# Expert stage and combine stage put into one program, with a buffer for every graph's results

## The chip, the cores and the metric

The kernel runs on one core of one Trainium2 chip. The core has five engines that run their own instruction streams and meet only at semaphores: TensorE (PE, with its weight loads shown apart as PEld), VectorE (DVE), ScalarE (ACT), GpSimd (POOL) and SyncE (SP), which here only issues DMA transfers. Sixteen DMA engines move the data. The metric is the device time of one execution in microseconds; less is better. A change of 0.5% is 5.3 us.

## The reference, cut to what matters

The kernel computes one transformer layer over 16 graphs of 512 nodes with 128 features: attention with a learned adjacency, then a mixture of 8 experts of which each token uses 2. The part that the change touches is the end of the second half:

```
probs = softmax(flat @ router_w.T)
topk_probs, topk_idx = top_k(probs, 2)
topk_probs = topk_probs / (sum(topk_probs) + 1e-09)
gates = einsum('nk,nke->ne', topk_probs, one_hot(topk_idx, 8))
h = silu(einsum('nc,ehc->neh', flat, w1)) * einsum('nc,ehc->neh', flat, w3)
y = einsum('neh,ech->nec', h, w2)
out = einsum('ne,nec->nc', gates, y)
x = x + out
```

## The kernel before, in words

The kernel is three programs one after the other. Each is a block (`nc.Block()`), and at the end of a block every engine drains its own pipeline and all five meet at a barrier before any goes on.

The first block holds the projections and the attention (`stage_projections`, `stage_attention`). For every graph it also norms the rows, picks two experts for each token, and scatters the token's row twice into a DRAM buffer `rows_by_expert`, sorted by expert. The residual `x` of all graphs stays in the on-chip tile `m.x`. Two other large tiles of this block matter here: `m.v` (the values of all graphs, 128 partitions by 16 graphs by 512 floats) and `m.ex` (a ring of exponentials, 128 by 8 by 2 by 512 floats).

The second block is `stage_experts` (L1161). It walks over 72 blocks of 256 rows (`N_BLOCKS`). SP loads a block's rows and its expert's weights (L1313 to L1337), PE turns the rows (L1344), computes both hidden projections in split precision (L1355) and the output projection (L1368), ACT applies the silu (L1391) and copies the output rows into `yr` (L1397), and DVE splits, multiplies (L1296) and computes the DRAM row of every output row (`dest`). POOL then scatters the 256 output rows in two indirect DMAs (L1239) into the DRAM buffer `outs_by_choice`: first choice of token n to row n, second choice to row n + TOKENS. `act1`, `hid`, two of the four `w13` buffers and `w2` lie inside `m.ex` here. After its last step DVE computes the gates of all tokens (L1300 to L1306). POOL, which is the last to finish, waits until all scatters have landed (L1243 and L1244), and the block ends.

The third block is `stage_combine` (L1404). It goes over the 16 graphs with four buffers (`DEEP = 4`). For each graph b, in this order:

- SP loads the rows of the first and of the second choice, 256 KB each, into `got[:, q, 0]` and `got[:, q, 1]` (L1432), with q = b mod 4.
- ACT waits for both loads (L1459) and multiplies the first by its gate, in four instructions of 128x128 (L1460), in place.
- DVE waits for ACT (L1468) and adds the gated second choice, in four instructions of 128x128 (L1470), in place.
- POOL waits for DVE (L1479) and for the buffer's last store (L1481), and adds the residual in one instruction of 128x512 (L1482) into `res[:, q]`.
- SP waits for POOL (L1437) and stores the 256 KB result (L1438).

SP's order is written out: the loads of graphs 0 to 3 first, then in a loop "store graph b, load graph b + 4", then the last four stores:

```
for q in range(DEEP):
    load(q, q)
with sp.Fori(0, GRAPHS // DEEP - 1) as i:
    for q in range(DEEP):
        b = DEEP * i + q
        store(b, q)

        load(b + DEEP, q)
```

So the load of graph b + 4 is issued only after graph b has been combined, and there are never more than about four graphs between a load and its store. All engines run this block as a loop over i with the graph number in a register.

Of the kernel before, what the change touches and what calls it, by code (L numbers as in the profile page):

```python
# [29 lines left out]
P = 128  # L30
# [27 lines left out]
DEEP = 4  # L58
# [59 lines left out]
def place(nc, ctx):  # L118
# [44 lines left out]
    m.ident_ready = sem("ident_ready")  # L163
    return m
# [996 lines left out]
def stage_experts(nc, m, w13_d, w2_d, rows_d, outs_d):  # L1161

    with ExitStack() as ctx:
        def sb(name, shape, dt=F32):
            return ctx.enter_context(nc.sbuf_tensor(name, shape, dt))

        def sem(name):
            return ctx.enter_context(nc.semaphore(name))

        NB = N_BLOCKS  # L1170
        xT = sb("block_T", [P, 2, BLOCK])

        xT_parts = sb("block_T_parts", [P, 2, 2, BLOCK], F32R)
        w13_parts = sb("w13_parts", [P, 2, 2, 2 * FT * P], F32R)
        flat = m.ex[:, :, :, :].rearrange("p s h c -> p (s h c)")
        size = 2 * FT * P

        def part(n, shape, names, **sizes):
            return flat[:, n * size:(n + shape) * size].rearrange(f"p ({names}) -> p {names}", **sizes)
        m.w13 += [part(4 + q - EARLY, 1, "a t h", a=2, t=FT) for q in range(EARLY, DEEP)]  # L1180
        w13 = m.w13
        xr = m.xr = sb("block_rows", [P, DEEP, SUB, WIDE])
        w2 = m.w2 = part(6, 2, "q t c", q=DEEP, t=FT)
        rows_loaded = [sem(f"block_rows_loaded{q}") for q in range(DEEP)]
        act1 = part(0, 2, "u t c", u=2, t=FT)
        hid = part(2, 2, "u t c", u=2, t=FT)
        yr = sb("block_out", [P, DEEP, SUB, HID])
        second = sb("offset_if_second", [P, DEEP, SUB])
        odd_empty = sb("offset_if_empty", [P, DEEP, SUB])
        token_ready = sem("token_added")  # L1190
        dest = sb("row_of_result", [P, DEEP, SUB], mybir.dt.uint32)

        xT_psum, xT_ready, h_psum, act_ready, hid_ready, y_psum, y_ready = (sem(n) for n in (
            "block_turned", "block_T_ready", "h_ready", "silu_ready", "hidden_ready", "y_summed", "y_ready"))
        w_high, x_high, x_split = (sem(n) for n in (
            "weights_high", "rows_high", "rows_split"))
        off_ready, dest_ready, gate_steps = sem("offset_ready"), sem("dest_ready"), sem("gate_steps")
        tsum = sb("top_sum", [P, 2, GRAPHS * TILES])
        y_out = [sem(f"block_stored{q}") for q in range(DEEP)]

        H = [m.psum[:, 0:FT, :], m.psum[:, FT:2 * FT, :]]
        XT, Y = m.psum[:, 6, :], m.psum[:, 7, :]

        def every_block(step):

            def walk(eng):
                with eng.Fori(0, NB // DEEP) as i:
                    for q in range(DEEP):
                        step(DEEP * i + q, i, q)
            return walk  # L1210

        def staggered(step):


            def walk(eng):
                step(0, 0, 0)
                with eng.Fori(0, NB // DEEP - 1) as i:
                    for c in range(1, DEEP + 1):
                        step(DEEP * i + c, i + c // DEEP, c % DEEP)
                for j in range(NB - DEEP + 1, NB + 1):  # L1220
                    step(j, j // DEEP, j % DEEP)
            return walk

        def is_int(j, *values):
            return isinstance(j, int) and j in values

        with nc.Block() as block:
            @block.gpsimd
            def _(pool):
                def step(j, r, q):  # L1230

                    if q >= 2:
                        wait_alone(pool, m, y_out[q - 2], 16 * SUB * (r + 1))
                    else:
                        wait_alone(pool, m, y_out[q + 2], 16 * SUB * r)
                    wait_alone(pool, m, y_ready, j + 1 + 1)
                    wait_alone(pool, m, dest_ready, j + 1)
                    for t in range(SUB):
                        pool.indirect_dma_start(  # L1239
                            outs_d[:, :], bass.IndirectOffsetOnAxis(ap=dest[:, q, t:t + 1], axis=0),  # L1240
                            yr[:, q, t, :], None).then_inc(y_out[q], 16)
                every_block(step)(pool)
                for q in range(DEEP):  # L1243
                    pool.wait_ge(y_out[q], 16 * SUB * (NB // DEEP))  # L1244

            @block.vector
            def _(dve):
                dve.sem_inc(hid_ready, 2)
                dve.sem_inc(act_ready, 2)

                def split_weights(j, r, q):

                    dve.wait_ge(m.w13_loaded[q], 16 * r + 16)
                    wait_pos(dve, h_psum, j - 1)
                    high, low = w13_parts[:, q % 2, 0, :], w13_parts[:, q % 2, 1, :]
                    whole = w13[q][:, :, :, :].rearrange("p a t h -> p (a t h)")
                    dve.tensor_copy(high, whole).then_inc(w_high, 1)
                    dve.wait_ge(w_high, j + 1)
                    dve.tensor_tensor(low, whole, high.bitcast(F32), ALU.subtract)

                def split_rows(j, q):
                    dve.wait_ge(xT_ready, j + 1)
                    high, low = xT_parts[:, q % 2, 0, :], xT_parts[:, q % 2, 1, :]
                    dve.tensor_copy(high, xT[:, q % 2, :]).then_inc(x_high, 1)
                    dve.wait_ge(x_high, j + 1)
                    dve.tensor_tensor(low, xT[:, q % 2, :], high.bitcast(F32), ALU.subtract  # L1266
                                      ).then_inc(x_split, 1)

                def step(j, r, q):
                    if is_int(j, NB):  # L1270
                        return
                    nxt = (j + 1, r + (q + 1) // DEEP, (q + 1) % DEEP)
                    if not is_int(j, NB - 1):
                        split_weights(*nxt)
                        split_rows(nxt[0], nxt[2])

                    wait_pos(dve, y_out[q], 16 * SUB * r)
                    dve.wait_ge(rows_loaded[q], 16 * r + 16)
                    dve.tensor_scalar(second[:, q, :], xr[:, q, :, FIRST], m.number[:, bass.ds(j, 1)],
                                      float(TOKENS), ALU.not_equal, ALU.mult).then_inc(off_ready, 1)  # L1280
                    dve.wait_ge(off_ready, j + 1)
                    if q % 2:

                        dve.tensor_scalar(odd_empty[:, q, :], xr[:, q, :, FIRST], 0.0,
                                          float(2 * BLOCK), ALU.is_lt, ALU.mult)
                        dve.tensor_tensor(second[:, q, :], second[:, q, :], xr[:, q, :, TOKEN], ALU.add
                                          ).then_inc(token_ready, 1)
                        wait_pos(dve, token_ready, 2 * r + q // 2 + 1)
                        dve.tensor_tensor(dest[:, q, :], second[:, q, :], odd_empty[:, q, :],
                                          ALU.add).then_inc(dest_ready, 1)  # L1290
                    else:
                        dve.tensor_tensor(dest[:, q, :], second[:, q, :], xr[:, q, :, TOKEN],
                                          ALU.add).then_inc(dest_ready, 1)
                    dve.wait_ge(act_ready, j + 1 + 2)
                    wait_pos(dve, y_psum, j - 1)
                    dve.tensor_tensor(hid[:, q % 2, :, :], act1[:, q % 2, :, :],  # L1296
                                      H[q % 2][:, :, BLOCK:2 * BLOCK], ALU.mult).then_inc(hid_ready, 1)
                def gates_of_all():
                    chain = Chain(dve, gate_steps, 0)
                    chain.link(dve.tensor_reduce(tsum[:, 0, :], m.top[:, :, :], AX.X, ALU.add))  # L1300
                    chain.link(dve.scalar_tensor_tensor(tsum[:, 1, :], m.total[:, :], 1e-9, tsum[:, 0, :],
# [4 lines left out]
                                      ALU.mult)  # L1306

                split_weights(0, 0, 0)
                split_rows(0, 0)
                staggered(step)(dve)  # L1310
                gates_of_all()

# [260 lines left out]
```

## Time and profile before

| what | us |
|---|---|
| median of three runs | 1065.41 (1065.21 to 1069.03) |
| the profiled execution's own time | 1064.56 |
| its span, first to last instruction | 1062.8 |
| last scatter instruction of the expert stage ends | 1010.55 |
| first load of the combine stage issued | 1015.34 |
| combine stage, first load issued to end of span | 47.5 |

Of the profiled execution, 1.8 us lie outside the span. Times inside it are counted from its first instruction. Over the whole span PE is busy 84%, DVE 76%, POOL 64% and ACT 53%, but in the last 50 us PE has nothing to do: that share says nothing about the stage that the change touches. The stages follow one another with a barrier between, so what ends the span is read from the last stage alone: for each engine what ended its idle time, and how far apart its repeating instructions lie. A busy time of an engine includes time in which an instruction was started but held up; this is seen when the same instruction is longer at one time than at another.

### The profile page before, as it was taken

What the parts mean: (1) busy time and instruction counts of PE and PEld (TensorE: products, weight loads), DVE (VectorE), ACT (ScalarE), POOL (GpSimd) and SP (SyncE); (2) the same over time, 40 slices, a digit from 0 to 9 for tenths busy, and PEclk for the clock granted to TensorE, in tenths of its full rate; (3) what the DMA queues carried; (4) which work ended last, traced back from release to release, by engine and by line L of the source; (5) the groups of instructions that cost most, each with busy time, mean ns of one, the idle gap of its engine ahead of it and who ended that gap; (6) DMA issues with size and microseconds to landing.
All of it is one profiled execution on the core that took longest, in us unless ns stands there. A gap on an engine that the chain in (4) does not pass through costs nothing. (4 is left out here: it accounts for less than half of the span.)

```text
span 1062.8 us, 21786 instructions
## 1 busy us (share of the span) xinstructions
PE 892.1 (84%) x5634; PEld 556.6 (52%) x5634; DVE 808.3 (76%) x1791; ACT 561.7 (53%) x1181; POOL 680.7 (64%) x479
## 2 busy tenths in 40 slices
PE   5866999999989988999899989618999999999800
PEld 3542334444444443444344434218999999999800
DVE  7968768888778778777887783247888988998746
ACT  6541646777666667675767676403333333333334
POOL 4540656687788788877887888652555555555534
PEclk9995879999999999999999999758999999999955
DMA  5985122134223331323132210036777777777367
GB/s 180 331 278 183 64 77 94 52 101 111 86 61 105 90 100 55 113 88 95 60 114 85 71 61 19 25 118 197 217 215 215 223 216 213 218 221 218 124 223 255
DMA packets 76740, 148.13 MB, mean 139 GB/s; under 512 B 17312, under 2 KB 38560, under 8 KB 74656
## 3 DMA queue, kind: packets, MB, share of 16 engines
q1 hardware_dynamic: 68000, 129.73, 40.9%
q0 software_dynamic: 8704, 17.97, 4.8%
q8 instruction: 16, 0.26, 0.1%
q14 instruction: 20, 0.16, 0.1%
HBM read 106.99 MB, written 40.13 MB: 138 GB/s over the span
## 5 line engine op out<-in xcount | busy, mean ns | idle before, releaser
L690 POOL TENSOR_TENSOR weights<-weights,adj_T 128x1024 f32<-128x1024 f32 x128 | 306.2, 2415 | 124.6 <-ACT weights L796 123.3
L796 ACT ACTIVATE weights<-psum 128x512 f32<-128x512 f32 x512 | 277.7, 595 | 185.4 <-PE psum L1058 183.9
L960 DVE TENSOR_REDUCE minus_max<-psum 128x2 f32<-128x1024 f32 x256 | 307.9, 1218 | 78.4 <-PE psum L1072 76.9
L1239 POOL DMA_INDIRECT outs_by_choice<-block_out,row_of_result x144 | 158.7, 1102 | 141.7 <-issue 61.0
L1058 PE MATMUL psum<-q_stack,k_stack 50*128 50x512 f32 x512 | 163.3, 515 | 21.3 <-ACT weights L796 19.7
L1355 PE MATMUL psum<-block_T_parts,w_parts 128*128 128x256 f32 x1296 | 175.8, 290 | 4.1 <-DVE block_T_parts L1266 2.9
L1355 PEld LDWEIGHTS psum<-block_T_parts,w_parts 128*128 128x128 f32 x1296 | 160.7, 192 | 13.4 <-DVE block_T_parts L1266 8.1
L700 POOL DMA_INDIRECT rows_by_expert<-xn,row_index x128 | 136.8, 1069 | 34.5 <-issue 31.6
L1018 PE MATMUL psum<-weights,v_pad 128*32 128x512 f32 x1024 | 141.8, 627 | 16.1 <-POOL weights L690 16.0
L1058 PEld LDWEIGHTS psum<-q_stack,k_stack 50*128 50x128 f32 x512 | 63.3, 189 | 169.6 <-ACT weights L796 114.1
L1072 PE MATMUL psum<-k_stack,q_stack 48*128 48x512 f32 x512 | 130.8, 442 | 11.7 <-DVE minus_max L960 8.8
L1052 PE MATMUL psum<-log_adj_T,four_ident 128*128 128x512 f32 x384 | 124.2, 448 | 6.4 <-ACT weights L796 5.4
L1383 ACT COPY block_T<-psum 128x256 f32<-128x256 f32 x72 | 26.8, 372 | 181.5 <-PE psum L1344 174.8
L1368 PE MATMUL psum<-weights 128*128 128x128 f32 x864 | 108.4, 275 | 0.6 <-DVE weights L1296 0.6
L1368 PEld LDWEIGHTS psum<-weights 128*128 128x128 f32 x864 | 102.1, 192 | 0.8 <-DVE weights L1296 0.7
L1052 PEld LDWEIGHTS psum<-log_adj_T,four_ident 128*128 128x128 f32 x384 | 67.3, 202 | 55.8 <-ACT weights L796 44.5
L1296 DVE TENSOR_TENSOR weights<-weights,psum 128x768 f32<-128x768 f32 x72 | 68.7, 954 | 3.1 <-ACT weights L1391 2.6
L1072 PEld LDWEIGHTS psum<-k_stack,q_stack 48*128 48x128 f32 x512 | 56.8, 199 | 18.8 <-DVE minus_max L960 12.9
L1391 ACT ACTIVATE weights<-psum 128x768 f32<-128x768 f32 x72 | 58.7, 816 | 2.0 <-PE psum L1355 2.0
L1018 PEld LDWEIGHTS psum<-weights,v_pad 128*32 128x32 f32 x1024 | 20.5, 110 | 65.1 <-issue 38.5
L1470 DVE SCALAR_TENSOR_TENSOR results_of_choices<-results_of_choices,gates 128x128 f32<-128x128 f32 x64 | 28.1, 500 | 24.2 <-ACT results_of_choices L1460 24.1
L1344 PE MATMUL psum<-ident,block_rows 128*128 128x128 f32 x144 | 28.0, 277 | 20.1 <-DMA block_rows<-rows_by_expert 20.1
(143 smaller groups left out, 1062.9 us busy)
## 6 DMA issues: line engine op xcount, KB each, us to landing
qk_parts_dram<-weights SPq DMA_DIRECT2D x16, 1024.0 KB, 5.0
adj_T<-adjT SPq DMA_DIRECT2D x16, 1024.0 KB, 5.1
w_block<-w SPq DMA_DIRECT2D x36, 384.0 KB, 3.2
weights<-w SPq DMA_DIRECT2D x72, 192.0 KB, 2.6
weights<-w SPq DMA_DIRECT2D x36, 384.0 KB, 3.4
q_stack<-qk_parts_dram SPq DMA_DIRECT2D x192, 64.0 KB, 2.2
k_stack<-qk_parts_dram SPq DMA_DIRECT2D x192, 64.0 KB, 2.2
block_rows<-rows_by_expert SPq DMA_DIRECT2D x72, 130.0 KB, 3.0
```

The costliest lines, as they stand in the source:

```text
L690: pool.tensor_tensor(ex[:, s % RING, :, :], ex[:, s % RING, :, :], adj[:, u, s % HALF // 2, :].unsqueeze(1).to_broadcast([P, 2, NODES]), A ...
L700: pool.indirect_dma_start(rows_d[:, :], bass.IndirectOffsetOnAxis(ap=pos2[:, cu, t, k:k + 1], axis=0), xn[:, cu, t, :], None).then_inc(sca ...
L796: act.activation(ex[:, s % RING, h, :], ST[h], ACT.Exp, scale=DH ** -0.5).then_inc(exp_ready, 1)
L960: dve.tensor_reduce(mx[:, 2 * (1 - u) + g, col:col + HALF + 1:HALF], SM[s % 2], AX.X, ALU.max, negate=True).then_inc(max_done, 1)
L1018: last = pe.matmul(OT[32 * head:32 * head + 32, :], vp[:, vu, t, g * GROUP + head, :], ex[:, (s + j // 2) % RING, j % 2, :], start=(t == 0 ...
L1052: pe.matmul(ST[h], ident4[:, :], mask[:, u, part, kt // 2, :], start=(part == 0), stop=False)
L1058: pe.matmul(ST[h], ks[row:row + ROWS + SHIFTS, buf, pair, kt * P:(kt + 1) * P], qs[row:row + ROWS + SHIFTS, buf, pair, :], start=not maske ...
L1072: last = pe.matmul(SM[s % 2][:, h, :], qs[row:row + ROWS, buf, pair, qt * P:(qt + 1) * P], ks[row:row + ROWS, buf, pair, :], start=True, s ...
L1239: pool.indirect_dma_start(outs_d[:, :], bass.IndirectOffsetOnAxis(ap=dest[:, q, t:t + 1], axis=0), yr[:, q, t, :], None).then_inc(y_out[q] ...
L1296: dve.tensor_tensor(hid[:, q % 2, :, :], act1[:, q % 2, :, :], H[q % 2][:, :, BLOCK:2 * BLOCK], ALU.mult).then_inc(hid_ready, 1)
L1355: last = pe.matmul(H[q % 2][:, t, a * BLOCK:(a + 1) * BLOCK], w13_parts[:, q % 2, w, c:c + P], xT_parts[:, q % 2, x, :], start=(i == 0), s ...
L1368: last = pe.matmul(Y[:, t2 * P:(t2 + 1) * P], hid[:, (q - 1) % 2, t, t2 * P:(t2 + 1) * P], w2[:, (q - 1) % DEEP, t, :], start=(t == 0), st ...
```

## The change

The code of the expert stage stays as it is but is returned as five functions, one for each engine, as the attention stage already does; the combine stage is rewritten in the same form; and one block runs the experts' function and then the combine's function on each engine. The barrier between the two stages is gone, and there is one semaphore more, `gates_ready`, which DVE raises with the last instruction of `gates_of_all`. In the place of the barrier SP waits for the four `block_stored` semaphores (the scatters' landing) ahead of its first load; POOL keeps its own wait on them.

The tiles `got` and `res` and their rotation over four buffers are gone. The first choice of graph b is loaded into `m.v[:, b]`, the second into the b-th sixteenth of `m.ex`, and POOL writes the result over the first choice. As every graph has its own place, SP issues all 32 loads, graph by graph, and only then waits for results and issues the 16 stores. POOL no longer waits for an earlier store. The graph numbers are constants in the code, without loops. The sizes of all instructions and transfers are the same.

```diff
+    m.gates_ready = sem("gates_ready")
...
-def stage_experts(nc, m, w13_d, w2_d, rows_d, outs_d):
+def stage_experts(nc, ctx, m, w13_d, w2_d, rows_d, outs_d):
...
-        y_out = [sem(f"block_stored{q}") for q in range(DEEP)]
+    y_out = m.y_out = [sem(f"block_stored{q}") for q in range(DEEP)]
...
             dve.tensor_tensor(m.gates[:, :, :], m.top[:, :, :],
                               tsum[:, 0, :].unsqueeze(2).to_broadcast([P, GRAPHS * TILES, TOP]),
-                              ALU.mult)
+                              ALU.mult).then_inc(m.gates_ready, 1)
...
+    return Programs(sync, gpsimd, vector, tensor, scalar)
+
+
+def stage_combine(nc, ctx, m, outs_d, out_d):
...
+    first = m.v[:, :, :].rearrange("p b (t c) -> p b t c", c=HID)
+    other = m.ex[:, :, :, :].rearrange("p s h (t c) -> p (s h) t c", c=HID)
+    got = (first, other)
+    loaded = [sem(f"results_loaded{b}") for b in range(GRAPHS)]
+    stored = sem("stored")
+    gated, added, res_ready = sem("first_gated"), sem("choices_added"), sem("result_ready")
+
+    def sync(sp):
+        for q in range(DEEP):
+            sp.wait_ge(m.y_out[q], 16 * SUB * (N_BLOCKS // DEEP))
+        for b in range(GRAPHS):
+            for k in range(TOP):
+                row = b * NODES + k * TOKENS
+                sp.dma_start(got[k][:, b, :, :],
+                             outs_d[row:row + NODES, :].rearrange("(p t) c -> p t c", p=P)
+                             ).then_inc(loaded[b], 16)
+        for b in range(GRAPHS):
+            sp.wait_ge(res_ready, b + 1)
+            sp.dma_start(out_d[b, :, :].rearrange("(p t) c -> p t c", p=P), first[:, b, :, :]
+                         ).then_inc(stored, 16)
+        sp.wait_ge(stored, 16 * GRAPHS)
+
+    def scalar(act):
+        def step(b):
+            for t in range(TILES):
+                if t == 0:
+                    act.wait_ge(loaded[b], 32)
+                last = act.activation(first[:, b, t, :], first[:, b, t, :], ACT.Copy,
+                                      scale=m.gates[:, b * TILES + t, 0:1])
+            last.then_inc(gated, 1)
+        act.wait_ge(m.gates_ready, 1)
+        for b in range(GRAPHS):
+            step(b)
+
+    def vector(dve):
+        def step(b):
+            dve.wait_ge(gated, b + 1)
+            for t in range(TILES):
+                last = dve.scalar_tensor_tensor(other[:, b, t, :], other[:, b, t, :],
+                                                m.gates[:, b * TILES + t, 1:2],
+                                                first[:, b, t, :], ALU.mult, ALU.add)
+            last.then_inc(added, 1)
+        dve.wait_ge(m.gates_ready, 1)
+        for b in range(GRAPHS):
+            step(b)
+
+    def gpsimd(pool):
+        def step(b):
+            pool.wait_ge(added, b + 1)
+
+            pool.tensor_tensor(first[:, b, :, :], other[:, b, :, :],
+                               m.x[:, b * TILES:(b + 1) * TILES, :], ALU.add
+                               ).then_inc(res_ready, 1)
+        for b in range(GRAPHS):
+            step(b)
+
+    return Programs(sync, gpsimd, vector, None, scalar)
...
-        stage_experts(nc, m, w13, w2, rows, outs)
-        stage_combine(nc, m, outs, out)
+        with ExitStack() as inner:
+            experts = stage_experts(nc, inner, m, w13, w2, rows, outs)
+            combine = stage_combine(nc, inner, m, outs, out)
+            with nc.Block() as block:
+                @block.sync
+                def _(sp):
+                    experts.sync(sp)
+                    combine.sync(sp)
...
```

## Rows read from the trace of the kernel before

**Rows 1.** Timeline from the last scatters to the end: start, length, engine, line, operation

```profile
1006.19 0.29 DVE L1304 TENSOR_TENSOR gates<-top_probs_of_all,top_sum 128x128 f32<-128x128 f32 x1
...
1009.59 0.96 POOL L1239 DMA_INDIRECT outs_by_choice<-block_out,row_of_result  x1 [0.30 <-DMA outs_by_choice<-block_out,row_of_result]
...
1015.34 3.67 SPq L1432 DMA_DIRECT2D results_of_choices<-outs_by_choice  x8
...
1018.94 1.28 ACT L1460 ACTIVATE results_of_choices<-results_of_choices,gates 128x128 f32<-128x128 f32 x4 [11.76 <-DMA results_of_choices<-outs_by_choice]
...
1021.01 4.01 ACT L1460 ACTIVATE results_of_choices<-results_of_choices,gates 128x128 f32<-128x128 f32 x12 [0.79 <-DMA results_of_choices<-outs_by_choice]
```

**Rows 2.** Barrier after the expert stage (lines L1244, L1227): duration ns min/median/max, first and last start

```profile
L1244 POOLq EVENT_SEMAPHORE  x2: 17/30/43, 1009.3 to 1011.9; - x2
...
L1227 POOLq DRAIN  x1: 3003/3003/3003, 1012.1 to 1012.1; - x1
```

**Rows 3.** Timeline of the combine stage, POOL's residual adds: start, length

```profile
1021.91 1.26 POOL L1482 TENSOR_TENSOR result<-results_of_choices,x_all 128x512 f32<-128x512 f32 x1 [11.37 <-DVE results_of_choices L1470]
1024.30 1.45 POOL L1482 TENSOR_TENSOR result<-results_of_choices,x_all 128x512 f32<-128x512 f32 x1 [1.13 <-DVE results_of_choices L1470]
1026.35 1.26 POOL L1482 TENSOR_TENSOR result<-results_of_choices,x_all 128x512 f32<-128x512 f32 x1 [0.59 <-DVE results_of_choices L1470]
1028.46 1.26 POOL L1482 TENSOR_TENSOR result<-results_of_choices,x_all 128x512 f32<-128x512 f32 x1 [0.85 <-DVE results_of_choices L1470]
...
1046.26 1.26 POOL L1482 TENSOR_TENSOR result<-results_of_choices,x_all 128x512 f32<-128x512 f32 x1 [1.12 <-DVE results_of_choices L1470]
1048.64 1.26 POOL L1482 TENSOR_TENSOR result<-results_of_choices,x_all 128x512 f32<-128x512 f32 x1 [1.12 <-DVE results_of_choices L1470]
1051.98 1.26 POOL L1482 TENSOR_TENSOR result<-results_of_choices,x_all 128x512 f32<-128x512 f32 x1 [2.08 <-DVE results_of_choices L1470]
...
1059.00 1.26 POOL L1482 TENSOR_TENSOR result<-results_of_choices,x_all 128x512 f32<-128x512 f32 x1 [0.86 <-DVE results_of_choices L1470]
```

**Rows 4.** Who waited for whom, window 1015 to 1063: us in total, times, longest

```profile
POOL result L1482 <- DVE results_of_choices L1470: 29.0, 16, 11.4
ACT results_of_choices L1460 <- DMA results_of_choices<-outs_by_choice: 28.7, 14, 11.8
DVE results_of_choices L1470 <- ACT results_of_choices L1460: 24.1, 13, 13.9
```

**Rows 5.** Timeline of DVE's adds, each row from a window opening there: start, rest of run

```profile
1024.56 3.72 DVE L1470 SCALAR_TENSOR_TENSOR results_of_choices<-results_of_choices,gates 128x128 f32<-128x128 f32 x6
...
1025.83 2.45 DVE L1470 SCALAR_TENSOR_TENSOR results_of_choices<-results_of_choices,gates 128x128 f32<-128x128 f32 x5
...
1026.09 2.19 DVE L1470 SCALAR_TENSOR_TENSOR results_of_choices<-results_of_choices,gates 128x128 f32<-128x128 f32 x4
...
1026.35 1.93 DVE L1470 SCALAR_TENSOR_TENSOR results_of_choices<-results_of_choices,gates 128x128 f32<-128x128 f32 x3
...
1027.68 0.60 DVE L1470 SCALAR_TENSOR_TENSOR results_of_choices<-results_of_choices,gates 128x128 f32<-128x128 f32 x2
```

**Rows 6.** Line L1470 (DVE's adds): duration ns min/median/max, first and last start

```profile
L1470 DVEq FUSED_REGOPS  x64: 80/80/99, 1020.3 to 1057.0; - x64
L1470 DVE SCALAR_TENSOR_TENSOR results_of_choices<-results_of_choices,gates x64: 335/340/1405, 1020.4 to 1058.5; 128x128 f32<-128x128 f32 x64
```

**Rows 7.** Chosen windows of the end: busy us (instructions) by engine, PE clock, DMA share, GB/s

```profile
1015.34:1063.00 47.66, 0.00 (x0) 0.00 (x0) 28.11 (x64) 20.43 (x64) 20.67 (x16) 0.50 0.77 264
...
1031.00:1054.00 23.00, 0.00 (x0) 0.00 (x0) 14.97 (x36) 11.44 (x38) 11.50 (x9) 0.50 0.94 323
...
1012.20:1015.34 3.14, 0.00 (x0) 0.00 (x0) 0.00 (x0) 0.00 (x0) 0.00 (x0) 0.50 0.00 0
1015.34:1016.34 1.00, 0.00 (x0) 0.00 (x0) 0.00 (x0) 0.00 (x0) 0.00 (x0) 0.50 0.12 6
1061.00:1062.00 1.00, 0.00 (x0) 0.00 (x0) 0.00 (x0) 0.00 (x0) 0.00 (x0) 0.50 0.70 262
```

More of the change, by code:

```diff
@@ new lines, in stage_combine, with sb, sem, sync @@
+def stage_combine(nc, ctx, m, outs_d, out_d):
+    def sb(name, shape, dt=F32):
+        return ctx.enter_context(nc.sbuf_tensor(name, shape, dt))
+    def sem(name):
+        return ctx.enter_context(nc.semaphore(name))
+    first = m.v[:, :, :].rearrange("p b (t c) -> p b t c", c=HID)
[4 more added lines that the diff above has]
+    gated, added, res_ready = sem("first_gated"), sem("choices_added"), sem("result_ready")
+    def sync(sp):
+        for q in range(DEEP):
+            sp.wait_ge(m.y_out[q], 16 * SUB * (N_BLOCKS // DEEP))
[10 more added lines that the diff above has]
+        sp.wait_ge(stored, 16 * GRAPHS)
+    def scalar(act):
+        def step(b):
[8 more added lines that the diff above has]
+            step(b)
+    def vector(dve):
+        def step(b):
[8 more added lines that the diff above has]
+            step(b)
+    def gpsimd(pool):
+        def step(b):
[6 more added lines that the diff above has]
+    return Programs(sync, gpsimd, vector, None, scalar)
@@ L1523, in _ @@
                     attend.scalar(act)
-        stage_experts(nc, m, w13, w2, rows, outs)
-        stage_combine(nc, m, outs, out)
+        with ExitStack() as inner:
[6 more added lines that the diff above has]
+                    combine.sync(sp)
+                @block.gpsimd
+                def _(pool):
+                    experts.gpsimd(pool)
+                    combine.gpsimd(pool)
+                @block.vector
+                def _(dve):
+                    experts.vector(dve)
+                    combine.vector(dve)
+                @block.tensor
+                def _(pe):
+                    experts.tensor(pe)
+                @block.scalar
+                def _(act):
+                    experts.scalar(act)
+                    combine.scalar(act)
 def layout(x, adj, Wq, Wk, Wv, Wo, bo, router_w, w1, w2, w3):
```

463 lines of the change are left out of this document (191 added, 272 removed).

## The prediction

> **What bounds the kernel now.** The change leaves everything up to the last scatter as it is, so I read the end of the timeline first. The last scatter instruction of the expert stage ends at 1010.55 (1009.59 + 0.96), the first load of the combine stage is issued at 1015.34, and the gates have been there since 1006.5 [rows 1]. The lines of the barrier say what fills the gap: POOL's wait for the scatters' landing ends at 1011.9, and then its drain takes 3.00 us [rows 2]. Nobody else works in that time.
>
> Then the combine stage. In the list of waits the chain is plain: POOL waits for DVE, DVE for ACT, ACT for the loads, 24 to 29 us each [rows 4]. Read alone, this says that the loads are the bound and that having them all early frees the whole stage. The timeline of POOL's 16 adds says less. From the first to the last start they take 1059.00 - 1021.91 = 37.09 us, 15 steps of 2.47 on average; where nothing is late, the step is 2.38 (1046.26 to 1048.64), and the late ones are like the 3.34 from 1048.64 to 1051.98 [rows 3]. The 2.38 is no transfer: it is POOL's 1.26 and then 1.12 of waiting for DVE, whose four adds were started during POOL's add but did not get on. One of DVE's adds takes 0.34 in the median and 1.405 at worst [rows 6]: the long ones are those that met POOL's. The one started at 1024.56 has its successor only at 1025.83, just after POOL's 1.45 from 1024.30 is over; the others follow each other at 0.26 [rows 3, 5]. So DVE and POOL take turns, and the turn is nearly all of the step.
>
> **The handover.** Removed: the barrier with POOL's drain. SP now waits for the same four semaphores as POOL did; that wait was over at 1011.9, and with a little for the waits themselves I put the first load at 1012.05 in place of 1015.34: **3.3 us gained** [rows 1, 2]. The drain does not vanish; POOL's next drain stands at the end of the program, some 45 us after the last scatter. If it is time that POOL needs after its scatters, it is over by then; if it is a price of the instruction, it starts after the last add and runs beside the last store, which needs 2.5 us from POOL's end at 1060.26 to the end of the span at 1062.8 [rows 3]. Price 0, at worst 3.0 - 2.5 = 0.5, at best 0. The new wait of SP has nothing queued behind it but the combine's own loads. DVE's and ACT's wait for `gates_ready` costs nothing: the gates lead the first load by 5.6 us.
>
> **The ramp.** From the first load to the first ACT instruction takes 3.60 us, to POOL's first add 6.57 (1021.91 - 1015.34), and to its second another 2.39 [rows 1, 3]. Before, eight loads stood in the queue then, now up to 32, and transfers in flight side by side can delay the first. Bounds: 0 (in order), and 1.0, by the second graph, whose ACT work starts 2.07 after the first's though ACT needs only about 1.3 [rows 1]. I take 0.
>
> **The steady part.** With each graph at its own place, ACT never waits for a load if the loads come faster than the graphs are used. A graph is 0.524 MB; at the 323 GB/s that the queue held for 23 us it takes 1.62 us, less than any step [rows 7]. ACT itself needs about 1.3 (12 instructions in 4.01) [rows 1]. So DVE has always something to do, and the step is what DVE and POOL need together. This state is in the trace once, after the first four loads: POOL's starts at 1024.30, 1026.35, 1028.46, steps of 2.05 and 2.11 [rows 3]. Here DVE goes on with the next graph's adds while POOL is still being told, and one add is caught inside POOL's time: the adds at 1026.09 and 1026.35 belong to the graph after, the latter held until POOL ends, and only two are left to do, the first at 1027.68 [rows 5]. The sum checks: 1.26 + 0.07 + 3 x 0.26 = 2.11. I take **2.1** for 14 steps and 2.39 for the first: 31.8 in place of 37.09, **5.3 us gained**. Bounds: 2.0 (a little under the best step seen, since POOL's handover loses its register work) and 2.38 (nothing is gained from a DVE that is ahead).
>
> The page "SBUF — State Buffer" of the Trainium skill, section "Who interferes with whom", speaks against the 2.1: a VectorE instruction with two SBUF inputs and a GpSimd instruction that reads SBUF exclude each other for the whole instruction. Taken to the letter, it would make the steady part longer than it is now (under rival 1). The trace agrees that they exclude each other, but the 2.05 to 2.11 [rows 3] show that the adds' own lengths overlap by 0.08 and one of four is nearly free.
>
> **The stores and the end.** SP issues the 32 loads at 0.46 each (8 in 3.67 [rows 1]), so until 14.7 us after the first, 1026.8. The first results are ready by then, and their stores go behind all loads. SP has only the stores after that, so this costs nothing by itself. In bytes: 48 transfers of 262,144 bytes are 12.58 MB; the DMA engines start 0.96 us after the first issue (6 GB/s in the first 1.00 us [rows 7]), at 1013.0, and at 323 GB/s they are done at 1013.0 + 38.9 = 1051.9. POOL's last add by the sum above starts at 1012.05 + 6.57 + 31.8 = 1050.4 and ends at 1051.7: the backlog of stores is just worked off, and the last one finds a nearly free queue, as before. The end stays 3.8 us after POOL's last start. The register work that goes with the loops (0.08 before each of DVE's adds) lies inside the 0.26 between them and is priced at 0 [rows 5, 6].
>
> **The sum.** 3.3 + 5.3 = 8.6 us. The profiled execution took 1064.56, so 1055.96; the median of the runs lies 0.85 above it, so **1056.8**. PE, the attention and the experts are not touched.
>
> **Rivals.**
>
> 1. The turns stay at 2.38. For it: that is the commonest undisturbed step. Against it: in those steps ACT was late and DVE idle before its adds. Gain 3.3 + (37.09 - 15 x 2.38 = 1.4) = 4.7: 1060.7. Chance 0.14. The strictest turns, with nothing overlapped, are steps of 4 x 0.34 + 1.26 = 2.62, or 39.3 for the 15: a gain of 3.3 - 2.2 = 1.1, 1064.3; the 2.38 of now all but excludes it, chance 0.01. This last is what the Trainium skill's lock, above, would give.
>
> 2. DMA becomes the bound. For it: between 1031 and 1054 the DMA engines were already 94% busy at 323 GB/s [rows 7], while moving 0.786 MB for each graph; the forecast wants the same rate with no hole. At 300 GB/s the last byte moves at 1013.0 + 41.9 = 1054.9; before, it moved in 1061 to 1062 [rows 7] and the span ended 0.8 later, so the end is 1055.7, a gain of 7.1: 1058.3. Chance 0.20. The Trainium skill, page "DMA: Bandwidth & Descriptors", section "Queues, rings and completion order", says that each DMA engine takes a ring's descriptors in order; then the first store would move no data before the last load has, and the backlog is worked off at the end as reckoned.
>
> 3. Slower than before, by the same place: loads first and all stores behind them. If the queue with this order averages less than 12.58 MB / (1062.0 - 1013.0) = 257 GB/s, the last store lands later than before; at 240 GB/s 1013.0 + 52.4 + 0.8 = 1066.2, or 1068.8 on the median. The whole stage had 264 GB/s on average, with its holes [rows 7], and the busy 23 us speak clearly against less. Chance 0.04.
>
> 4. The change does not do what it says at the handover: what took 3.0 us is not the barrier's but the scatters' own, and the first load still goes out at 1015.3. Then 5.3 alone: 1060.1. Against it: no byte moves between 1012.2 and 1015.3 [rows 7], and POOL had seen the landing [rows 2]. Chance 0.03.
>
> **How the numbers follow.** The forecast has 0.58. A measurement of this kernel can tell about 0.5% (5.3 us) from no change. Faster by more, under 1060.1: the forecast, most of rival 2 and a little of the rest, 0.80. Within 0.5%: rival 1 in both forms, half of rival 4, the slow end of rival 2, 0.16. Slower by more: rival 3, 0.04. The range goes down to a step of 2.0 (1.4 us less, 1055.4) and a run's scatter, 1054.5, and up to rival 1 with 0.5 for the drain, 1061.5.
>
> **What would show it.** First load 0.1 to 0.3 us after the scatters' landing; SP's 32 loads in one run of about 14.7 us; POOL's steps at 2.05 to 2.15 with 0.6 to 0.9 of idle time between; ACT's waits for loads gone after the second graph; no DMA hole until the loads are through; POOL's drain at the end no longer than its last add. Wrong: steps of 2.38 with ACT ahead (rival 1); POOL finished well before the last bytes, with SP waiting for the stores for more than 3 us (rivals 2 and 3); a first load at 1015 (rival 4).

## The result, and the profile after

The changed kernel takes 1057.18 us in the median of 14 runs (1051.93 to 1062.87), the kernel before 1066.25 in 14 runs beside them (1063.48 to 1069.63). The ratio is 0.9912, with a 95% interval of 0.9892 to 0.9933: by it 9.4 us less, between 7.1 and 11.5. The forecast was 1056.8 us, in a range of 1054.5 to 1061.5. The profiled execution took 1056.04 us, with a span of 1054.2.

As everything up to the last scatter is unchanged, the end can be cut into four pieces, counted from the end of POOL's last scatter instruction, and compared with the terms of the prediction:

| piece, us | before | predicted | after |
|---|---|---|---|
| last scatter instruction ends, to first load issued | 4.79 | 1.50 | 1.39 |
| first load to POOL's first add | 6.57 | 6.57 | 6.09 |
| POOL's 15 steps, first add to last | 37.09 | 31.8 | 31.39 |
| POOL's last add to end of span | 3.8 | 3.8 | 4.5 |
| sum | 52.3 | 43.7 | 43.4 |

So 8.9 us of the gain lie in these pieces.

The timeline of the changed kernel (start, length, engine, line, operation; [rows 1, 3] show the same places before):

```profile
1009.86 0.96 POOL L1237 DMA_INDIRECT outs_by_choice<-block_out,row_of_result  x1 [0.30 <-issue]
1012.21 0.33 SPq L1421 DMA_DIRECT2D v_all<-outs_by_choice  x1
...
1015.59 1.28 ACT L1435 ACTIVATE v_all<-v_all,gates 128x128 f32<-128x128 f32 x4 [8.10 <-DMA weights<-outs_by_choice]
...
1018.30 1.26 POOL L1458 TENSOR_TENSOR v_all<-weights,x_all 128x512 f32<-128x512 f32 x1 [7.48 <-DVE weights L1446]
...
1020.65 1.26 POOL L1458 TENSOR_TENSOR v_all<-weights,x_all 128x512 f32<-128x512 f32 x1 [1.09 <-DVE weights L1446]
...
1020.91 28.70 DVE L1446 SCALAR_TENSOR_TENSOR weights<-weights,gates,v_all 128x128 f32<-128x128 f32 x56 [0.34 <-ACT v_all L1435]
1021.08 17.45 ACT L1435 ACTIVATE v_all<-v_all,gates 128x128 f32<-128x128 f32 x52 [0.20 <-DMA weights<-outs_by_choice]
...
1028.38 22.93 SPq L1426 DMA_DIRECT2D out<-v_all  x16
...
1037.35 1.31 POOL L1458 TENSOR_TENSOR v_all<-weights,x_all 128x512 f32<-128x512 f32 x1 [0.76 <-DVE weights L1446]
1039.41 1.30 POOL L1458 TENSOR_TENSOR v_all<-weights,x_all 128x512 f32<-128x512 f32 x1 [0.76 <-DVE weights L1446]
...
1049.69 1.26 POOL L1458 TENSOR_TENSOR v_all<-weights,x_all 128x512 f32<-128x512 f32 x1 [0.75 <-DVE weights L1446]
```

To be seen: the first load goes out 1.39 us after the last scatter instruction. From the fourth graph on ACT never waits again (52 instructions in one run of 17.45) and DVE has no idle time from 1020.91 on (56 in one run of 28.70). With both ahead, POOL's adds still lie 2.06 apart, 1.31 of work and 0.75 of waiting for DVE. Those 56 adds of DVE would take some 15 us at their undisturbed 0.26; the other 14 they were held up by POOL's. So the loads no longer bound the steps, and the stage is not free: the turns of DVE and POOL set it. One such turn in full, two of POOL's adds and four of DVE's (each row of DVE from a window opening there: start, rest of run):

```profile
1031.17 1.31 POOL L1458 TENSOR_TENSOR v_all<-weights,x_all 128x512 f32<-128x512 f32 x1 [0.76 <-DVE weights L1446]
1031.28 9.59 DVE L1446 SCALAR_TENSOR_TENSOR weights<-weights,gates,v_all 128x128 f32<-128x128 f32 x17
1032.55 8.31 DVE L1446 SCALAR_TENSOR_TENSOR weights<-weights,gates,v_all 128x128 f32<-128x128 f32 x16
1032.81 8.05 DVE L1446 SCALAR_TENSOR_TENSOR weights<-weights,gates,v_all 128x128 f32<-128x128 f32 x15
1033.08 7.79 DVE L1446 SCALAR_TENSOR_TENSOR weights<-weights,gates,v_all 128x128 f32<-128x128 f32 x14
1033.23 1.31 POOL L1458 TENSOR_TENSOR v_all<-weights,x_all 128x512 f32<-128x512 f32 x1 [0.75 <-DVE weights L1446]
```

The add started at 1031.28 has its successor only at 1032.55, 0.07 after POOL's end. Only two adds of the graph are then left, at 1032.55 and 1032.81; the one at 1033.08 already belongs to the next graph, as POOL starts before it can be over. POOL's wait of 0.75 is 0.07, 0.26 between the two, 0.34 for the second, and 0.08 until POOL starts.

The waits of the combine stage (us in total, times, longest; before in [rows 4]), then SP's own:

```profile
POOL v_all L1458 <- DVE weights L1446: 19.4, 16, 7.5
DVE weights L1446 <- ACT v_all L1435: 11.8, 3, 10.2
ACT v_all L1435 <- DMA weights<-outs_by_choice: 9.8, 4, 8.1
```

```profile
SPq L1426 <- POOL v_all L1458: 16.2, 11, 1.7
SPq L1506 <- DMA out<-v_all: 1.7, 1, 1.7
SPq L1506 <- PEq L1506: 1.0, 1, 1.0
```

What is left of ACT's and DVE's waits is the first load's flight. The last line is larger than before, where it was 0.2: after the last store has landed SP waits another 1.0 us at the final barrier. The lines of that barrier name who is late (duration ns min/median/max, first and last start; before in [rows 2]):

```profile
L1506 POOLq DRAIN  x1: 4328/4328/4328, 1049.7 to 1049.7; - x1
L1506 SPq COMPARE_BRANCH  x1: 38/38/38, 1053.0 to 1053.0; - x1
```

POOL's last add ends at 1050.95, its drain at 1054.03. That is 3.08 us of drain behind the add: the 3.00 us that the old barrier showed has moved to the end of the program, where the last store covers only two thirds of it.

### The profile page after: what moved, and what is told of

It is laid out like the page before. It is cut to its first block and busy times, and to the rows that moved or that the text cites. A ratio compares the mean times of both kernels' runs of the same rounds, so it can differ in the third digit from the quotient of the medians.

```text
span 1054.2 us, 21445 instructions
## 1 busy us (share of the span) xinstructions
PE 896.2 (85%) x5634; PEld 558.4 (53%) x5634; DVE 811.2 (77%) x1791; ACT 561.6 (53%) x1181; POOL 681.7 (65%) x479
## 5 line engine op out<-in xcount | busy, mean ns | idle before, releaser
L968 DVE SCALAR_TENSOR_TENSOR weights<-adj_T,weights 128x1024 f32<-128x1024 f32 x32 | 41.0, 1281 | 0.0
```

## The experiments

All ratios are to the kernel before, run on the same chip in the same rounds; the changed kernel itself was not run again beside them, so a small difference between its ratio and theirs says little. Between executions the part ahead of the combine stage varies: in the profiled runs below the last scatter instruction ends between 1007.55 and 1014.45. So beside the ratio each experiment is read by the pieces of the table, which do not contain that part.

**The barrier put back.** Two blocks again, own places and load order kept:

```diff
             with nc.Block() as block:
                 @block.sync
                 def _(sp):
                     experts.sync(sp)
-                    combine.sync(sp)
...
+            with nc.Block() as block:
+                @block.sync
+                def _(sp):
+                    combine.sync(sp)
...
```

> The changed kernel with the barrier put back between the stages; own places and all loads ahead of all stores stay. My theory (handover and turns are two gains that add): first load again 4.8 us behind the end of the last scatter instruction, POOL's 3.0 us drain back at the barrier and gone from the end, steps of 2.06 as in the changed kernel. So 3.4 lost, 0.9 regained at the end: some 6.5 us under the kernel before, ratio 0.994. Rival A (the gain is all in the order of the loads): ratio 0.991 as with the whole change. Rival B (the gain is all in the handover): ratio 1.000.

Measured: ratio 0.9958 (0.9939 to 0.9978), between the kernel before and the changed one; 0.994 was expected, at the edge of the interval. The first load goes out at 1017.24, 4.93 us after the last scatter instruction, POOL's steps are 2.06, and the last piece is 1058.2 - 1054.50 = 3.7. The lines of the two barriers:

```profile
L1506 POOLq DRAIN  x1: 3000/3000/3000, 1013.9 to 1013.9; - x1
```

```profile
L1526 POOLq DRAIN  x1: 1376/1376/1376, 1054.5 to 1054.5; - x1
```

The sum of the pieces is 45.9 against 43.4, and 6.4 under the kernel before. So the handover is worth 3.5 us, 0.8 of which the late drain takes back; the remaining 0.2 lies in the ramp (5.76) and the steps (31.50). The two gains add; A and B both fall, as their ratios lie outside the interval.

**Four graphs ahead.** SP's old order in the new program:

```diff
-        for b in range(GRAPHS):
-            for k in range(TOP):
+        def load(b):
+            for k in range(TOP):
...
+        for b in range(4):
+            load(b)
         for b in range(GRAPHS):
             sp.wait_ge(res_ready, b + 1)
             sp.dma_start(out_d[b, :, :].rearrange("(p t) c -> p t c", p=P), first[:, b, :, :]
                          ).then_inc(stored, 16)
+            if b + 4 < GRAPHS:
+                load(b + 4)
```

> The changed kernel with SP's order of before: loads of four graphs, then store b, load b + 4; one program and own places stay. My theory: handover gained as in the changed kernel (first load 1.4 us behind the last scatter instruction), but POOL's steps again 2.3 to 2.5 on average with late ones of over 3; ratio 0.997 to 0.998. Rival A (order is all): ratio 1.000. Rival C (own places and constant addresses make the steps short, not the order): steps of 2.06 and ratio 0.991.

Measured: ratio 0.9967 (0.9946 to 0.9987). The handover is 1.38, and POOL's 15 steps take 1051.22 - 1016.24 = 34.98, late ones of 2.90 and 2.65 among them. That is within the expectation on the average step (2.33), but no step is over 3, and the commonest is 2.27 where it was 2.38 before. The ratio lies a little under the 0.997 to 0.998 expected; its interval leaves out A (1.000) and C (0.991). The order is worth 3.6 us of the steps here, 34.98 against 31.39, but the sum is also 2.1 us under the 37.09 of before although the order is the same. Something other than the order was worth 2.1 here. It is taken up below.

**Half of POOL's add.** It leaves out the residual and the second choice for half of the nodes:

```diff
-            pool.tensor_tensor(first[:, b, :, :], other[:, b, :, :],
-                               m.x[:, b * TILES:(b + 1) * TILES, :], ALU.add
+            pool.tensor_tensor(first[:, b, 0:2, :], other[:, b, 0:2, :],
+                               m.x[:, b * TILES:b * TILES + 2, :], ALU.add
```

> The changed kernel with POOL's add on 2 of 4 tiles of each graph; it leaves out the residual and the second choice for half of the nodes, all transfers stay. My theory (DVE and POOL take turns): POOL's add 0.65, the step falls from 2.06 by about 0.6 to 1.4 or 1.5, and the stage by 8 to 9 us, unless the transfers (12.58 MB at 390 GB/s, 32 us) end it first: 7 to 9 us under the changed kernel, ratio to before 0.983 to 0.985. Rival D (the step is set by DVE, ACT or the loads alone): step stays 2.06, ratio 0.991.

Measured: ratio 0.9869 (0.9837 to 0.9901), the middle a little over the 0.983 to 0.985 expected, the sum of the pieces 37.8. POOL's adds in the timeline:

```profile
1031.43 0.77 POOL L1458 TENSOR_TENSOR v_all<-weights,x_all 128x256 f32<-128x256 f32 x1 [0.75 <-DVE weights L1446]
1032.95 0.77 POOL L1458 TENSOR_TENSOR v_all<-weights,x_all 128x256 f32<-128x256 f32 x1 [0.75 <-DVE weights L1446]
```

The step is 1.52. POOL's own time fell from 1.31 to 0.77, by 0.54, the waiting for DVE stayed 0.75, and the step fell by 0.54. POOL's work is on the path in full, though DVE had never to wait for a result of POOL. That is what turns look like, and D falls. The 15 steps shrink by 31.39 - 24.12 = 7.3 us, but the stage by 5.6, less than the 7 to 9 expected: the last add is over at 1039.7, and the last store lands 5 us later. The 12.58 MB moved between 1009.94 and 1044.30, at 366 GB/s: here the transfers are the next bound, rival 2 of the prediction, one change further on.

**The drain early.** One line, behind POOL's wait for the scatters' landing:

```diff
         for q in range(DEEP):
             pool.wait_ge(y_out[q], 16 * SUB * (NB // DEEP))
+        pool.drain()
```

> The changed kernel with one drain more on POOL, right behind its wait for the scatters' landing, where POOL has some 6 us with nothing to do. My theory (the first drain after indirect DMAs costs POOL about 3 us, wherever it stands): this drain takes 3.0 us hidden behind the first loads, and the one at the end 1.3, no longer than the last add; SP ends the program 0.9 us earlier, ratio to before 0.990 or 0.991. Rival E (every last drain takes 3 us more than the add): the end stays, ratio 0.991 to 0.992.

Measured: ratio 0.9917 (0.9884 to 0.9950), which cannot tell 0.9 us from none. The trace can. The added drain, and the one of the final barrier:

```profile
L1243 POOLq DRAIN  x1: 3000/3000/3000, 1011.5 to 1011.5; - x1
```

```profile
L1507 POOLq DRAIN  x1: 1374/1374/1374, 1048.7 to 1048.7; - x1
```

The first takes 3.00 us beside the first loads' flight, the last is over 0.1 us after the add, and the last piece is 1052.4 - 1048.74 = 3.7 in place of 4.5. The sum of the pieces is 42.4 against 43.4. So E falls: it is the first drain after the 144 indirect DMAs of the expert stage that takes about 3 us, whether it stands 1.5 us or 40 us behind the last of them, and not a time that POOL needs after its scatters.

**The residual add on DVE.** As POOL's work is on the path anyway, the faster engine can do it:

```diff
+        def residual(b):
+            dve.wait_ge(added, b + 1)
+            dve.tensor_tensor(first[:, b, :, :], other[:, b, :, :],
+                              m.x[:, b * TILES:(b + 1) * TILES, :], ALU.add
+                              ).then_inc(res_ready, 1)
         dve.wait_ge(m.gates_ready, 1)
-        for b in range(GRAPHS):
+        step(0)
+        for b in range(1, GRAPHS):
             step(b)
+            residual(b - 1)
+        residual(GRAPHS - 1)

     def gpsimd(pool):
-        def step(b):
...
+        pass
```

> The changed kernel with the residual add moved from POOL to DVE (128x512, one graph behind DVE's four adds); POOL does nothing in the combine stage, and its last drain stands behind the scatters. My theory (the turns are the bound, and the transfers are next): DVE needs 4 x 0.26 + 0.7 = 1.75 a graph, 28 us in all; the 12.58 MB at the 366 GB/s of the half-add run take 34.4 us and set the end: 6 to 8.5 us under the changed kernel, ratio to before 0.984 to 0.986. Rival F (DVE's add of two on-chip operands is as slow as POOL's, 1.2 or more): steps of 2.3 or more, ratio 0.993 or over.

Measured: ratio 0.9854 (0.9828 to 0.9881), the fastest kernel of the study, 1048.72 us beside 1062.92. DVE's timeline, and two windows (busy us and instructions of PE, PEld, DVE, ACT, POOL; PE clock, DMA share, GB/s):

```profile
1024.10 1.14 DVE L1446 SCALAR_TENSOR_TENSOR weights<-weights,gates,v_all 128x128 f32<-128x128 f32 x4
1025.15 0.68 DVE L1453 TENSOR_TENSOR v_all<-weights,x_all 128x512 f32<-128x512 f32 x1
1025.76 1.13 DVE L1446 SCALAR_TENSOR_TENSOR weights<-weights,gates,v_all 128x128 f32<-128x128 f32 x4
1027.41 1.14 DVE L1446 SCALAR_TENSOR_TENSOR weights<-weights,gates,v_all 128x128 f32<-128x128 f32 x4
```

```profile
1010.00:1046.00 36.00, 0.00 (x0) 0.00 (x0) 26.60 (x80) 20.42 (x64) 0.00 (x0) 0.50 0.95 350
...
1044.00:1045.00 1.00, 0.00 (x0) 0.00 (x0) 0.00 (x0) 0.00 (x0) 0.00 (x0) 0.50 0.70 266
```

All five operations of a graph on one engine take 1.65 (1.75 was expected, from 0.7 for the large add; it starts before the last small one is over), less than two engines in turns (2.06): alone DVE does 128x512 in 0.68 where POOL needs 1.26. F falls. The end comes 37.3 us after the last scatter instruction, 6.1 less than in the changed kernel (6 to 8.5 expected). DVE sets the steps and is through at 1042.96; the last store is known to have landed at 1046.1, and the program ends 3.5 us after DVE's last add, where it was 2.4 after POOL's in the run with the early drain. So a backlog of stores sets the end, by about 1.1 us. POOL's drain stands behind the scatters here and is hidden.

**POOL's part as a loop.** Order and places of the changed kernel, POOL's graph numbers out of registers:

```diff
-            pool.tensor_tensor(first[:, b, :, :], other[:, b, :, :],
-                               m.x[:, b * TILES:(b + 1) * TILES, :], ALU.add
+            pool.tensor_tensor(first[:, bass.ds(b, 1), :, :].squeeze(1),
+                               other[:, bass.ds(b, 1), :, :].squeeze(1),
+                               m.x[:, bass.ds(b * TILES, TILES), :], ALU.add
                                ).then_inc(res_ready, 1)
-        for b in range(GRAPHS):
-            step(b)
+        with pool.Fori(0, GRAPHS // DEEP) as i:
+            for q in range(DEEP):
+                step(DEEP * i + q)
```

> The changed kernel with POOL's part of the combine stage as a loop over graphs again, with addresses and waits out of registers; order and places stay. It tells what the constant graph numbers are worth. Theory G (the register work lies in the handover from DVE to POOL, 0.1 us each time): steps of 2.06 grow to 2.1 to 2.2, the stage by 1 to 2 us, ratio 0.992 to 0.993. Rival H (with DVE ahead, the turns and not the handover set the step): steps stay within 0.05 of 2.06, ratio 0.991.

Measured: ratio 0.9941 (0.9918 to 0.9964). Taken alone it leans to G and leaves out the 0.991 of H. The steps in the trace, however, are 2.06:

```profile
1045.61 1.37 POOL L1458 TENSOR_TENSOR v_all<-weights,x_all  x1 [0.69 <-DVE weights L1446]
1047.66 1.37 POOL L1458 TENSOR_TENSOR v_all<-weights,x_all  x1 [0.69 <-DVE weights L1446]
```

POOL starts at another moment, waits 0.69 in place of 0.75 and is held 0.06 longer, and the step is the same: on the steps H holds. The sum of the pieces is 44.0 against 43.4, the difference a first step of 2.70 in place of 2.35 and a ramp longer by 0.20. The ratio stays unexplained in part: 0.6 us is 0.0006, while it lies 0.0029 over the changed kernel's. Whether that is scatter, with the changed kernel measured on another occasion, or lies ahead of the combine stage, no run here tells.

**Eight graphs ahead.** The four-ahead edit with 8 in place of 4.

> The changed kernel with the loads of eight graphs ahead, then store b, load b + 8. It tells whether the lead of the loads or the absence of mixed loads and stores makes the step. Theory K (a lead of some graphs is enough): steps of 2.06 after the third graph and ratio 0.991 as with the whole change. Rival L (loads and stores side by side are slower, as the 327 GB/s of the four-ahead run beside 390 in the changed kernel): ACT falls behind again in the second half, average step 2.15 or more, ratio 0.993 or over.

Measured: ratio 0.9915 (0.9885 to 0.9946), sum of the pieces 43.5, steps of 2.06 from the third add to the last. ACT waits a little for each load in the second half, 0.63 to 0.69 at a time and once 1.01, and no longer passes that on. K holds. L falls by the steps; the interval of the ratio alone would not exclude it. Twenty microseconds here, with loads and stores side by side from 1021.9 on and then 8 stores alone from 1038.2, and 23 with four ahead:

```profile
1020.00:1040.00 20.00, 0.00 (x0) 0.00 (x0) 18.87 (x38) 15.86 (x51) 12.57 (x10) 0.50 1.05 399
```

```profile
1019.00:1042.00 23.00, 0.00 (x0) 0.00 (x0) 15.86 (x40) 11.30 (x36) 12.67 (x11) 0.50 0.97 327
```

So loads beside stores do not hold the rate down by themselves; the order with fewer transfers queued had the lower rate. Whether that is the fewer transfers in flight or the moments without a new one is not separated here.

**Where the four-ahead run's 2.1 us came from.** Two more kernels, with one profiled execution each: the four-ahead kernel with POOL's loop, and with loops on ACT, DVE and POOL. What is read of them is their steps, not their times.

> The four-ahead kernel (commonest step 2.27, sum of its 15 steps 34.98) with POOL's graph numbers in registers and a loop, as in the kernel before (2.38, 37.09). Theory M (with ACT late, every handover is on the path, and POOL's register work of 0.1 us is in it): commonest step 2.35 to 2.40, sum 36 to 37. Rival N (the difference came from elsewhere: the shared buffers, or ACT's and DVE's registers): step 2.27, sum within 0.5 of 35.0.

> The same with ACT's, DVE's and POOL's graph numbers all in registers and loops; only the places and the single program are left of the change. Theory M: step 2.38 and sum 36.5 to 37.5, as in the kernel before, little more than with POOL's loop alone. Rival P (places of their own help by themselves): sum under 36.

Measured: 1058.63 - 1021.79 = 36.84 with POOL's loop, 1055.85 - 1018.53 = 37.32 with all. The commonest step is 2.47 in both, over the 2.35 to 2.40 and the 2.38 expected; before it was 2.38 with one of POOL's three addresses out of a register and not all three. A turn of the first of them, and one of the four-ahead run with constants:

```profile
1048.73 1.26 POOL L1462 TENSOR_TENSOR v_all<-weights,x_all  x1 [1.21 <-DVE weights L1450]
1048.94 1.99 DVE L1450 SCALAR_TENSOR_TENSOR weights<-weights,gates,v_all 128x128 f32<-128x128 f32 x4 [0.48 <-ACT v_all L1439]
1051.20 1.26 POOL L1462 TENSOR_TENSOR v_all<-weights,x_all  x1 [1.21 <-DVE weights L1450]
```

```profile
1044.31 1.26 POOL L1462 TENSOR_TENSOR v_all<-weights,x_all 128x512 f32<-128x512 f32 x1 [1.39 <-DVE weights L1450]
1045.30 1.21 DVE L1450 SCALAR_TENSOR_TENSOR weights<-weights,gates,v_all 128x128 f32<-128x128 f32 x4 [1.07 <-ACT v_all L1439]
1046.59 1.26 POOL L1462 TENSOR_TENSOR v_all<-weights,x_all 128x512 f32<-128x512 f32 x1 [1.01 <-DVE weights L1450]
```

In both, DVE's adds start late, under POOL's, and end 0.94 after it. From their end to POOL's next start it takes 0.27 with the loop and 0.08 with constants. In the kernel before it was 0.19 (DVE's four from 1046.47 end at 1048.45, POOL starts at 1048.64). So the three commonest steps are one sum: 1.26 + 0.93 + 0.08, 0.19 or 0.27 = 2.27, 2.38 and 2.46. M holds in that POOL's register work is in every turn when ACT is late; what it had too small was its size, 0.19 in place of 0.1. P and N fall: places of their own are worth nothing by themselves. With DVE ahead the same work is hidden, as the loop experiment showed.

## Why the prediction held, and where it was off

The measured 1057.18 us lies 0.4 over the forecast. In the pieces the forecast is 0.3 too high, and that is the sum of four misses: 0.1 at the handover, 0.5 in the ramp and 0.4 in the steps came out better than forecast, 0.7 at the end worse. That they nearly cancel is luck. The kernel before measured 1066.25 beside it and not the 1065.41 that the forecast started from, so the gain came out over the 8.6 us forecast.

**The handover** held: 3.4 us less between the last scatter instruction and the first load (3.3 forecast), and the barrier put back takes 3.5.

**The turns** held: 2.06 a step where 2.1 was forecast, 31.39 for the 15 where 31.8 was, and half of POOL's add takes exactly its own saving off the step. The mechanism is the one forecast, one add held and two left over. Rival 1, steps of 2.38 with ACT ahead, did not come. Its strictest form neither: the step is 2.06 and not 2.62, since DVE's four adds cost 0.75 beside POOL's and not 1.36. The Trainium skill, page "SBUF — State Buffer", section "Who interferes with whom", has the two engines exclude each other for a whole instruction. The trace agrees in that POOL's time adds to DVE's in full (1.31 to 0.77, step 2.06 to 1.52) and that an add started under POOL's ends after it. The 2.62 was a wrong price for that: it counts each add at its own 0.34, though they follow each other at 0.26, and one is begun before POOL's start.

**The ramp** was mis-sized by 0.48: 6.09 in place of 6.57. ACT starts 3.38 us after the first load and not 3.60, DVE 0.12 after ACT and not 0.19, POOL 0.17 after DVE and not 0.36. The first is no effect of the change that could be told: it lies between 3.14 and 3.63 in the runs above. The last two are the registers' work: with POOL's loop back its part is 0.31 again. The prediction priced this work at 0 because it lies inside the 0.26 between DVE's adds, and for POOL named it only for its lower bound. In the steady part with DVE ahead it is hidden. Behind a wait it is not, and there the constants alone were worth 2.1 us in the old order.

**The end** was the step that failed, by 0.7 to 0.9 us. "At worst 3.0 - 2.5 = 0.5": the drain was seen as either POOL's own need after the scatters or a price of the instruction, and priced at 0 as the first. It is the second. The bound was also too small, since the 2.5 from POOL's last add to the end of the span holds the final barrier too; the store itself covers 2.1 (1050.95 to 1053.0). The early drain shows it: the last piece is 3.7 with it, and the 3.00 us have gone with the first drain. (The upper end of the range adds up to 1060.7 + 0.5 = 1061.2 and not 1061.5; nothing hangs on it.)

**The transfers** were misread, without harm to the sum. "Already 94% busy at 323 GB/s" was taken for nearly full, and the arrival of a graph for 1.62 us. In the changed kernel the DMA engines moved 387 to 401 GB/s in each 5 us from 1018 to 1043, so there was no backlog of stores at the end. Rival 2 was therefore farther off than its chance of 0.20 said, and rival 3 out of reach. SP's 32 loads took 16.2 us to issue (1012.21 to 1028.38) and not 14.7, also without harm: the stores were through well before the last add.

Parts of the gain overlap. The order with POOL still in a loop, but ACT's and DVE's graph numbers constant, takes 5.4 us off the steps (31.71 for the 15), the constants in the old order (four ahead) 2.1, both together 5.7.

## What to carry to other kernels

When an engine waits for a late one, look for a stretch of the same trace in which it was not late: the distance of its instructions there is what the fix can give. Here it was 2.05 to 2.11 against 2.38, and 2.06 came, where the list of waits promised the whole stage. If two engines take turns in a trace, as DVE and POOL do here, moving work from the slower to the faster one can beat sharing it (1.65 against 2.06). Price a barrier by who is late at it, and ask where that engine's work goes when the barrier does.

## What the runs showed of the hardware that was not expected

- The first drain of POOL after its 144 indirect DMAs takes 3.00 us, 1.5 us after the last instruction of them or 40 us later (3.08 then, behind the add); the next drain takes about 0.1 behind the add. At the end of the first block, after 128 scatters, it took 1.38 in each of these runs; why less is open, and so a rule for indirect DMAs in general is not shown.
- A DMA share near 1 in the windows is not the ceiling. With loads for four graphs ahead 0.97 goes with 327 GB/s, with eight ahead 1.05 with 399, with the same transfers of 256 KB, loads and stores in both. The median flight of a load rose from 3.7 us to 6.6 with all 32 queued, the first graph's did not: ACT started 3.38 us after the first issue, 3.60 before.
